# Row transfers of the negated maxima issued by ScalarE instead of SyncE, in a cross-attention and mixture-of-experts kernel

**Profile.** One profiled execution on the slowest core, in us unless ns is written; L12 is line 12 of the kernel. 1 busy time (PEld: TensorE's weight loads), 2 busy tenths in 40 slices (PEclk: granted clock), 3 DMA queues, 4 the chain that ended last, 5 costly groups with the idle time before them and its releaser, 6 DMA issues.

```text
span 439.3 us, 11904 instructions
## 1 busy us (share of the span) xinstructions
PE 375.1 (85%) x3332; PEld 284.1 (65%) x3332; DVE 343.1 (78%) x936; ACT 282.0 (64%) x580; POOL 300.6 (68%) x552
## 2 busy tenths in 40 slices
PE   0556699999999999999999999999999976199960
PEld 0444477677777777787777878787666554076750
DVE  6106658897999999999999999998999574369970
ACT  2534298887979797887979788888856742022210
POOL 3766755766888888888888788888553355227773
PEclk9965889999999999999999999999999986579995
DMA  6399763645555464655455364555623311285321
GB/s 212 86 259 294 263 177 88 165 138 142 149 146 151 123 174 132 173 155 158 141 144 170 100 178 144 164 154 161 175 63 97 98 50 53 69 262 170 104 94 60
DMA packets 59834, 64.08 MB, mean 146 GB/s; under 512 B 6579, under 2 KB 56725, under 8 KB 59666
## 3 DMA queue, kind: packets, MB, share of 16 engines
q1 hardware_dynamic: 54738, 51.01, 41.5%
q0 software_dynamic: 4224, 12.08, 7.7%
q10 hardware_dynamic: 832, 0.53, 0.4%
HBM read 21.59 MB, written 16.93 MB: 88 GB/s over the span
## 4 chain that ended last, share of the span: by engine, by line
PE 68%; DVE 12%; DMA 6%; issue 5%; POOL 3%; ACT 2%; SPq 1%; POOLq 0%; DVEq 0%; ACTq 0%
PE bank L1011 15%; PE bank L1058 12%; PE bank L1042 12%; PE bank L1028 12%; PE bank L1118 6%; DVE mx L794 4%; DMA qs<-parts 3%; PE bank L1002 3%; PE bank L1219 3%; PE bank L1128 2%; POOL out L596 2%; DMA out<-ks,g_tok 2%; PE bank L1205 1%; DVE an L818 1%; SPq L353 1%
## 5 line engine op out<-in xcount | busy, mean ns | idle before, releaser
L619 ACT ACTIVATE probs<-bank 128x512 f32<-128x512 f32 x256 | 143.4, 593 | 56.8 <-PE bank L1028 55.9
L794 DVE TENSOR_REDUCE mx<-bank 128x2 f32<-128x512 f32 x256 | 164.7, 681 | 18.1 <-PE bank L1042 16.6
L1042 PE MATMUL bank<-ks,qs 99*128 99x256 bf16 x512 | 100.3, 279 | 10.7 <-DMA qs<-parts 6.8
L1028 PE MATMUL bank<-qs,ks 102*128 102x256 bf16 x512 | 98.3, 274 | 1.1 <-ACT probs L619 0.8
L1058 PE MATMUL bank<-probs,v_sb 128*32 128x256 f32 x1024 | 68.7, 385 | 0.1
L1042 PEld LDWEIGHTS bank<-ks,qs 99*128 99x128 bf16 x512 | 44.5, 100 | 30.4 <-DVE mx L794 16.3
L1028 PEld LDWEIGHTS bank<-qs,ks 102*128 102x128 bf16 x512 | 43.4, 98 | 25.0 <-ACT probs L619 11.2
L596 POOL DMA_INDIRECT out<-ks,g_tok x32 | 32.4, 1012 | 21.2 <-DVE ks L969 14.5
L563 POOL DMA_INDIRECT slots_d<-rows,sloti x32 | 33.4, 1044 | 14.9 <-DVE sloti L894 8.3
L1058 PEld LDWEIGHTS bank<-probs,v_sb 128*32 128x32 f32 x1024 | 26.6, 109 | 24.9 <-issue 12.4
L488 POOL TENSOR_TENSOR qk<-qk,parts 128x512 f32<-128x512 f32 x32 | 39.5, 1236 | 3.2 <-ACT parts L678 3.2
(11 more groups left out here) (108 smaller groups left out, 677.0 us busy)
## 6 DMA issues: line engine op xcount, KB each, us to landing
ks<-parts SPq DMA_DIRECT2D x96, 128.0 KB, 2.7
qs<-parts SPq DMA_DIRECT2D x96, 128.0 KB, 2.6
slots_d<-weT POOLq DMA_DIRECT2D x8, 520.0 KB, 7.2
x_sb<-in_x SPq DMA_DIRECT2D x16, 256.0 KB, 3.1
c_sb<-in_ctx SPq DMA_DIRECT2D x16, 256.0 KB, 2.9
xr<-in_x SPq DMA_DIRECT2D x16, 256.0 KB, 2.8
out<-rows SPq DMA_DIRECT2D x16, 256.0 KB, 3.0
g_rows<-slots_d SPq DMA_DIRECT2D x7, 520.0 KB, 5.2
```

The lines of the kernel that those rows point to most:

```text
L619: a.activation(probs[:, n % PROBS], P2[n % 2][:, :], ACT.Exp, scale=SCALE).then_inc(exp_done, 1)
L794: v.tensor_reduce(mx[:, h // HH, :, h % HH], P1[h % 2][:, :].rearrange("p (q t) -> p q t", q=TC), AX.X, ALU.max, negate=True).then_inc(max ...
L1028: r = t_.matmul(P2[n % 2][:, j * S:(j + 1) * S], ks[0:KROWS, slot, h, c * P:(c + 1) * P], qs[0:KROWS, slot, h, :], start=True, stop=True)
L1042: r = t_.matmul(P1[h % 2][:, q * S:(q + 1) * S], qs[0:XROW, s, h, q * P:(q + 1) * P], ks[0:XROW, s, h, :], start=True, stop=True)
```

**Starting point.**

| | before |
|---|---|
| median of 3 runs | 443.86 us (441.79 to 445.26) |
| the profiled execution | 441.2 us, span 439.3 us |
| granted TensorE clock, whole span | 0.931 of full speed |
| busy: PE, DVE, POOL, ACT | 375.1, 343.1, 300.6, 282.0 us |
| the 32 row transfers on SyncE's queue | 0.704 to 0.792 us each to issue |
| SyncE waiting for the evacuation into nm_rows | 79.9 us in 30 waits |
| ScalarE waiting for score matmuls, 60 to 330 us | 43.1 us in 93 waits |

**Reference program.**

```python
x = x + xattn(layernorm(x), ctx, ctx, mask)          # x, ctx: (16, 256, 256)
#   q, k, v = split_heads(. @ W + b)                  16 heads of 16
#   logits  = q k^T / 4 + mask * -1e9
#   attn    = softmax(logits)                         over the 256 keys
#   ctx     = merge(attn v) @ Wo + bo
x = x + moe(layernorm(x))
#   expert  = argmax(softmax(x @ wg)), capacity 512 tokens of 4096 for each of 8
#   out     = gate * (x_e @ W[e]^T + b[e])
```

**Modification.** The two calls of `negmax_rows` leave SyncE's list. ScalarE waits, right behind each evacuation into `nm_rows`, for that evacuation's own signal, and issues the same transfer on its own queue. Sizes, buffers and the semaphores of the transfer stay.

```diff
--- before.py
+++ after.py
@@ -353,16 +353,6 @@
                                 sp.dma_start((qs, ks)[side][n:TERM:len(PAIRS), s],
                                              parts[:, side, part]).then_inc(stack_landed[side][s], 16)
 
-                def negmax_rows(half, st):
-
-                    if has(st, i, known):
-                        s = slot_of(slot, st)
-                        wait(sp, took["MTb" if half else "MTa"], i + st + 1)
-                        apart(sp)
-                        wait(sp, p2_ready, H * (i + st - 2))
-                        apart(sp)
-                        sp.dma_start(qs[XROW:KROWS, s, half * HH:(half + 1) * HH], nm_rows[:, half]).then_inc(nm_landed[half], 16)
-
                 def store(st):
                     if has(st, i, known):
                         s = slot_of(slot, st)
@@ -373,11 +363,9 @@
                 relayout("K", 1, 0)
                 relayout("K", 2, 0)
                 relayout("Q", 1, 0)
-                negmax_rows(0, -1)
                 relayout("Q", 2, 0)
                 load_c(2)
                 relayout("K", 0, 1)
-                negmax_rows(1, -1)
                 load_residual(0)
                 load_x(3)
                 mask_row(1)
@@ -689,6 +677,10 @@
                         act.wait_ge(made[task], i + st + 1)
                         wait(act, nm_landed[half], 16 * (i + st))
                         a.activation(nm_rows[:, half], bank_of(task)[:, :].bitcast(BF16)[0:NMP, 0:S], ACT.Copy).then_inc(took[task], 1)
+                        act.wait_ge(took[task], i + st + 1)
+                        apart(act)
+                        wait(act, p2_ready, H * (i + st - 2))
+                        act.dma_start(qs[XROW:KROWS, slot_of(slot, st), half * HH:(half + 1) * HH], nm_rows[:, half]).then_inc(nm_landed[half], 16)
 
                 def values(st):
                     if has(st, i, known):
```

**Estimate beforehand.** TensorE was taken to bound the steady middle; 443.9 us before, + 6 (first half) + 0.5 (second half) - 1.5 (ramp) = 448.9, stated as 448 us because some slip may be absorbed; range 441.5 to 455 us.

**Effect.** New time over old: 1.0227, so slower.

The changed kernel took 452.29 us (median, 449.71 to 453.51) against 442.85 us of the kernel before measured beside it: a ratio of 1.0227, 95% interval 1.0181 to 1.0273, slower by about 9.4 us. The profiled execution took 452.41 us with a span of 450.0 us (before 439.3 us) at nearly the same granted clock over the span, 0.937 (before 0.931). Some executions of a kernel run slower at a lower granted clock; ratios and their intervals leave those out, medians do not.

The account below looks back on a forecast made before the run.

Parts of the forecast that it names:

- TensorE is the bound, and ScalarE's delay reaches it by the exponential: Steady middle: TensorE busy all 90.00 us; the exponential after the evacuation starts near 202.95, not 201.89, delaying the score matmul.
- The issue costs ScalarE about 0.8 us and the signal 0.2: On ScalarE, per moved transfer: 0.79 us to issue, as on SyncE, and about 0.2 us to see the evacuation finished.
- The first half costs 0.4 us a batch, 6 us in all: First transfer of each batch: the score matmul slips some 0.4 us, TensorE cannot make it good; 15 batches, 6 us.
- The second half is nearly free, 0 to 0.1 us a batch: Second transfer of each batch: followed by 0.3 us of ScalarE idle time and exponentials wanted late; 0 to 0.1 us a batch.
- The ramp, the turns in which the pipeline fills, gives 1.5 us back: In the ramp, SyncE issues the queries' low part earlier, for which TensorE stood 2.05 us; credited 1.5 us.
- The strongest way to the other side: ScalarE's issue hides wholly and an earlier start of later batches doubles the ramp's gain, giving 441 us.
- the slip that the forecast took to be absorbed: Exponentials that run ahead may absorb some of the score matmul's slip, so the sum 448.9 was stated as 448 us.

**Why the time fell within the predicted range although one term was wrong.**

**The main cause.** The kernel became 9.4 us slower because ScalarE must see its own evacuation finished before it issues, so that the whole 0.74 us of the issue fall between two activations: 1.13 us of delay in a steady turn (one turn is one batch of the pipeline), of which TensorE, which had next to no idle time there (90.00 of 90 us busy from 150 to 240 us), feels 0.6 us at the first half of the heads and 0.3 us at the second. The fourteen turns from the first to the last output matmuls then take 277.3 us where they took 267.0 us. It is shown by three runs. A kernel with SyncE's list as before, in which ScalarE waits for the evacuation and issues a spare transfer that nobody reads, took 276.3 us for the 14 turns and 1.0231 of the time of before (1.0119 to 1.0343). The same spare transfer without the wait took 267.2 us and 1.0018, and the wait without a transfer 266.9 us and 1.003.

**TensorE is the bound, and ScalarE's delay reaches it by the exponential: right.** The prediction said that the exponential behind the evacuation would start about a microsecond later and hold up the score matmul that overwrites its bank. In the changed kernel TensorE's idle time before the score matmuls rose from 1.1 to 6.5 us, 6.0 of it ended by the exponentials. With the first half's transfer alone on ScalarE, that was TensorE's only new wait (5.7 us from 60 to 340 us).

**The issue costs ScalarE about 0.8 us and the signal 0.2: right in size.** It measured 0.74 us for the issue, 0.12 us from the evacuation's end to it and 0.18 us from it to the next exponential, 1.04 us of idle time in all; the overlap of two activations that is lost besides makes 1.13 us.

**The first half costs 0.4 us a batch, 6 us in all: too small per turn, right in sum by luck.** It was 0.6 us in a full turn. In the turn whose output matmuls start at 205.72 us the exponential came 1.19 us later than before and not 1.06, took 0.60 us and not 0.57, and the matmul started 0.05 us behind its end, for which the forecast left nothing. Moved alone, the first half lengthened the 14 turns by 6.2 us: too little in each turn and, counted for 15 batches, too many turns, as the first and the last two of the 14 did not grow.

**The second half is nearly free, 0 to 0.1 us a batch: wrong.** This is the step that failed. The forecast looked at the exponentials behind the evacuation, which TensorE wants late, and not at the activations directly behind it, the normalisation of x. TensorE transposes that result: before, it was ready at 212.23 us and the transposes began at 213.15, a slack of 0.92 us against a delay of 1.14 us. Moved alone, the second half made the kernel take 1.0104 times as long and its 14 turns 4.1 us longer, with the normalised x as TensorE's new wait (3.6 us in the profile). In its turn from 207.10 us the normalisation came 1.22 us later than before, and the transposes, which started 0.05 us behind its end, 0.36 us later. The forecast had 0.5 us for it.

**The ramp, the turns in which the pipeline fills, gives 1.5 us back: the wait is gone, but the changed kernel keeps less than that.** Without the first half's transfer in its list, SyncE issued the queries' low part at once, and the wait of TensorE for it is gone in the profiles of the three kernels in which SyncE no longer issues that half. In the five in which it does, the wait was 1.8 to 3.9 us. In the changed kernel the matmul that had waited came 1.65 us earlier, and the last turn of the ramp, in which ScalarE was held as in the others, took 1.46 us of it back: the first output matmuls stand at 83.89 us against 83.93. By the medians, 0.9 us came back outside the 14 turns (10.3 - 9.4); between the two profiles, whose spans differ by 10.7 us, nothing did. The kernel with wait and issue one piece of work later, which lengthens no turn, was 3.9 us faster than before; how much of that is this wait alone stays open, as the ramp differs from execution to execution.

**The strongest way to the other side,** that the issue hides wholly and the ramp's gain is doubled, at 441 us, is near what happens when wait and issue stand one piece of work later in ScalarE's list: 439.11 us against 443.05, ratio 0.9908. There the evacuation has ended while the next activation runs, and the issue runs beside it. The change as made puts the wait where nothing is left to run.

So the predicted 448 us was 4.3 us low. The second half is 3.6 us of that (4.1 measured, 0.5 forecast), the first half 0.2, the smaller gain outside the turns 0.6, and 0.9 us is the slip that the forecast took to be absorbed (448.9 rounded down to 448). The other way goes 1.0 us, as the kernel before had a median of 442.85 us and not 443.9. The growth was more than twice the forecast one (9.4 us for 4.1); the measured time lies in the range because the range was wide, 441.5 to 455 us.

The Trainium skill, DMA: Bandwidth & Descriptors, section "Issuing engines are not separate DMA queues", says that issuing from several engines "will only save the time on the sequencer it takes to initiate the DMA, which is usually small relative to the DMA itself". The runs agree that the queue as such is not what costs: with the same transfers on ScalarE's queue, wait and issue one piece of work later, the kernel took 439.11 us, against 443.05 with SyncE issuing. But small beside the transfer is not small for the kernel where the issuing engine feeds the bound: two issues of 0.74 us in each turn, right behind a wait, cost 10.3 us over 14 turns.

**What to carry to other kernels.**

In these runs ScalarE paid the whole issue when its sequencer had handed over nothing that still ran. A wait for the engine's own last result right ahead of the issue brings about that case; with the wait and the issue behind the next piece of work (one or two activations) the same transfers lengthened no turn (267.2 us for 14 turns, 267.0 before). To size such a delay, look at the activation directly behind the new issue and at the slack of its own reader, and do so at each place separately. A transfer taken out of an in-order issue list also frees those behind it: look for the gain where the list's wait was last to end, here in the ramp and not in the steady turns.

**What the runs showed of the hardware that was not expected.**

In the kernel with a spare transfer and no wait, ScalarE's sequencer issued that transfer (0.74 us, from 202.35) ahead of two activations that stand before it in the program and ran one after the other from 202.39 to 203.22. The Trainium skill, Advanced Engine Details and Errata, section "Sequencer Loop", describes it: engine instructions are pushed into a queue and wait there, while the sequencer goes on with what it executes itself. The traces agree: at one evacuation of the steady part in each kernel, ScalarE's next activation was delayed by 0.13 us with the issue alone, by 0.26 us with the wait alone, and by 1.10 us with both. The sum of the two alone is 0.39 us.
